# Features as 128 rows plus half a block in the main phase of a ViT tower

## The diff under test

Features 0 to 127 and 64 to 191 now lie as two overlapping blocks of 128 rows. A product over 192 features is one matmul of a whole block and one of the 64 rows left, which lie in rows 0 to 63 or 64 to 127 of the other block; matmuls on the two halves of the rows are issued side by side. Queries and keys of attention come out together as three pieces of 128 rows, and 24 smaller transfers stack them. Biases leave the row of ones: they are added with the copies, by bf16 matmuls or on GpSimd. Expert queries and keys lose their padding; of expert 2 two halves are moved across by two transfers that ScalarE queues, and ScalarE also queues the row of maxima. Row maxima go by four groups of three heads, attention output by three rounds of four. ScalarE applies the norms, GpSimd splits the maxima and adds two biases. Attention output is transposed and projected one step later, in stage DE; banks are regrouped: X two, W two.

```diff
 BANK_USERS (after)
+    "X": b1 b2 b3 b4 (maxn), e1 (fmaxn)        "Y": c1 f1 c2 c3 c4
+    "Z": a2 (qk_sum), d2 (fz_read), p (y_read)
+    "W0": y1 a1 cp v d1 vg f4                  "W1": y1 y2 e2 cp f2 f3 bt f4
...
-                def natural(to, xT, w, width):
-                    for b in range(2):
-                        for half in range(2):
-                            mm = nc.tensor.matmul(to[0:TB, b * width:(b + 1) * width],
-                                                  xT[0:contract(half), half, b * TB:(b + 1) * TB],
-                                                  w[0:contract(half), half, :], start=(half == 0), stop=(half == 1))
-                def widths(to, xT, w, at, m):
-                    for half in range(2):
-                        mm = nc.tensor.matmul(to, w[0:contract(half), half, at:at + m], xT[0:contract(half), half, :],
-                                              start=(half == 0), stop=(half == 1))
+                def whole_part(to, rows, stationary, moving, start):
+                    k = main_of(rows)                    # 1 for rows 0 to 63, else 0
+                    return mm_add(to, stationary[k], moving[k], start=start)
+                def side_part(to, rows, stationary, moving):
+                    k = 1 - main_of(rows)
+                    return mm_add(to, stationary[k][rows], moving[k][rows], stop=True)
+                def two_blocks(xT, w, done):
+                    for b, rows in enumerate((LOW, HIGH)):
+                        whole_part(W[0:TB, b, 0:D], rows, block_rows(xT, b), w, True)
+                    for b, rows in enumerate((LOW, HIGH)):
+                        side_part(W[0:TB, b, 0:D], rows, block_rows(xT, b), w).then_inc(sem[done], 1)
+                def project(st, xT, w, wide, width, first_wait, done, done_wide, bias):
...
+                    sides = (LOW, LOW, HIGH)
+                    for c in range(3):
+                        whole_part(to[c], sides[c], weights[c], x, c in (0, 2))
+                    st.wait_bank(pe, sem, "W0", first_wait)
+                    tokens = [W[0:TB, 0, b * width:(b + 1) * width] for b in range(2)]
+                    for b in range(2):
+                        whole_part(tokens[b], HIGH, block_rows(xT, b), wide, b == 0)
+                    if bias:
+                        for b in range(2):
+                            mm_add(tokens[b], ones16[:, :], fvgb16[:, :])
+                    side_part(to[0], sides[0], weights[0], x)
+                    side_part(to[2], sides[2], weights[2], x).then_inc(sem[done], 1)
+                    side_part(to[1], sides[1], weights[1], x).then_inc(sem[done], 1)
+                    for b in range(2):
+                        side_part(tokens[b], HIGH, block_rows(xT, b), wide).then_inc(sem[done_wide], 1)
...
-                def p_group(st, g):
+                def p_round(st, r):
+                    if r == 0:
+                        st.wait_bank(pe, sem, "Z", "p")
+                    wait_ready(pe, st, "cmasked", C, 2 * r + 4)
+                    bank, at = r // 2, (r % 2) * T
+                    for b in range(2):
+                        for i in range(4):
+                            h = 4 * r + i
+                            pb, col = PLACE[h % 3][b]
+                            mm = mm_add(Z[32 * i:32 * i + 2 * HD, bank, at + b * TB:at + T], vaug[:, k, b, h, :],
+                                        probs[:, h // 3, pb, col:col + T - b * TB], start=(b == 0), stop=(b == 1))
...
 order of TensorE in a step
-    b1 e2 a1 f1 a2 c1 d1 b2 c2 f2 p1 c3 b3 p2 c4 f3 p3 d2 p4 f4 b4 y1 e1 y2 e1_rest cp
+    y1 b1 c1 y2 a1 b2 e2 f1 cp a2 c2 b3 f2 d1 c3 b4 f3 d2 c4 bt p1 p2 f4 p3 e1
 order of ScalarE in a step
-    fmT xnT exp_f v,q_hi exp_c1 xn2T k_hi exp_c2 exp_c3 mids exp_c4 combT values_f sums_out qk_f mT ynT gate
+    exp_c1 ynT xnT fmT exp_f gate v exp_c2 norm2 highs xn2T exp_c3 mids combT norm1 qk_f,across values_f mT exp_c4 gate sums_out
```

More of the change, by code:

```diff
@@ L230, in vit_tower, with packed @@
         init = semaphore("init")
[L231 to L237, removed]
+        INITS = 7
+        def packed(name):
+            both = tables[:, CT[name]].rearrange("p (k n) -> p k n", k=2)
+            return both[:, 0, :], both[:, 1, :]
+        wqk, wv, wproj, fqk, fvg, wp = (packed(name) for name in PACKED)
+        rel = tables[:, CT["rel"]]
         ident = w128[:, C128["ident"]]
@@ L263, in vit_tower @@
         corner_out = semaphore("corner_out")
-        h_in = [semaphore(f"h_in{k}") for k in range(QUAD)]
+        h_in = [semaphore(f"h_in{k}") for k in range(2)]
+        hr_in = [semaphore(f"hr_in{k}") for k in range(2)]
+        across_in = [semaphore(f"across_in{k}") for k in range(2)]
+        pb_ps = semaphore("pb_ps")
         stack_in = [semaphore(f"stack_in{k}") for k in range(QUAD)]
@@ L420, in _ @@
                     nc.vector.memset(mhalf[:, :], -0.5).then_inc(consts_ready, 1)
+                    both = tables[:, CT["wqk"]].rearrange("p (k n) -> p k n", k=2)
+                    for queries in (slice(0, MAIN), slice(2 * MAIN, 2 * MAIN + ED)):
+                        nc.vector.tensor_scalar(both[:, :, queries], both[:, :, queries], HD ** -0.5, None, ALU.mult
+                                                ).then_inc(consts_ready, 1)
+                    nc.vector.tensor_tensor(qkbias[:, :], w128[:, C128["qkb"]], w128[:, C128["qks"]], ALU.mult
+                                            ).then_inc(consts_ready, 1)
@@ new lines, in _ @@
+                    dve.wait_ge(consts_ready, 16)
+                    for n in range(PARTS):
+                        one = w128[0:PARTS, C128["ident"].start + n:C128["ident"].start + n + 1]
+                        if n == 0:
+                            nc.vector.tensor_scalar(fvgb16[:, :], split16[:, 0, :], one, None, ALU.mult
+                                                    ).then_inc(consts_ready, 1)
+                        else:
+                            dve.wait_ge(consts_ready, 16 + n)
+                            nc.vector.scalar_tensor_tensor(out=fvgb16[:, :], in0=split16[:, n, :], scalar=one,
+                                                           in1=fvgb16[:, :], op0=ALU.mult, op1=ALU.add
+                                                           ).then_inc(consts_ready, 1)
@@ L422, in _ @@
+                    dve.wait_ge(pb_ps, 2)
+                    for b in range(2):
+                        nc.vector.tensor_tensor(projbias[:, b, :], W[0:TB, 0, 0:D], w128[0:TB, C128["projb"]][:, 0:D],
+                                                ALU.add).then_inc(consts_ready, 1)
                 @block.gpsimd
                 def _(pool):
-                    ones = [t[DH:DH + 1, :, :] for t in (xnT, xn2T, ynT, combT)]
-                    ones += [kstack[STACK:STACK + PARTS, :, :, :], vaug[:, :, :, :, HD:2 * HD], vf[:, :, :, :, ED:ED + 1]]
@@ L516, in _, with tokens, load_hr, stacks @@
             def _(sp):
+                def tokens(st, stage):
+                    return h_dram[st.image(stage)].rearrange("(b g) c d -> (g c) b d", b=2)
                 def load_h(st):
[L519 to L522, removed]
+                    k = st.slot(NEXT, 2)
+                    wait_ready(sp, st, "xn_ready", NEXT, back=2)
+                    sp.dma_start(ha[:, k], tokens(st, NEXT)).then_inc(h_in[k], 16)
+                def load_hr(st):
+                    k = st.slot(C, 2)
+                    wait_ready(sp, st, "h2_ready", C, back=2)
+                    sp.dma_start(hr[:, k], tokens(st, C)).then_inc(hr_in[k], 16)
+                def stacks(st):
+                    k, j = st.slot(A, QUAD), st.slot(A, 2)
+                    wait_ready(sp, st, "st_ps", A, back=QUAD)
+                    wait_ready(sp, st, "qk_lo", A)
+                    for b, (qpart, kpart) in enumerate(zip((0, 0, 0, 1, 1, 2), (0, 1, 2, 0, 1, 0))):
+                        rows = slice(b * HD, (b + 1) * HD)
+                        for stack, part, eight, four in ((qstack, qpart, slice(0, T), slice(0, ED)),
+                                                         (kstack, kpart, slice(T, 2 * T), slice(ED, 128))):
+                            sp.dma_start(stack[rows, k, 0:8], parts[:, j, part, eight]).then_inc(stack_in[k], 16)
+                            sp.dma_start(stack[rows, k, 8:HEADS], parts[four, j, part, 2 * T:3 * T]
+                                         ).then_inc(stack_in[k], 16)
+                def store(st):
+                    k = st.slot(F, 2)
+                    wait_ready(sp, st, "res_ready", F)
+                    sp.dma_start(out[st.image(F)].rearrange("(b p) d -> p b d", b=2), res[:, k]
+                                 ).then_inc(res_out[k], 16)
                 load_h(Step(0, -1))
@@ L527, in _ @@
                         load_h(st)
+                    if st.active(C):
+                        load_hr(st)
                     if st.active(A):
[L531 to L540, removed]
-                    if st.active(F):
```

(166 more changed lines are left out.)

740 lines of the change are left out of this document (397 added, 343 removed).

## The program it belongs to

```python
h = tokens(x) @ W + b                       # 64 x 196 x 192, five shifted copies folded in
a = layernorm(h)
q, k, v = split(a @ w_attn + b_attn)        # 12 heads of 16
s = (q * 16 ** -0.5) @ (k + rel).T          # causal
h = h + softmax(s) @ v @ w_proj + b_proj
a = layernorm(h)
gate = top-2 weights of softmax(relu(a @ Wg1 + bg1) @ Wg2 + bg2)
q, k = split(a @ Wqk + bqk)                 # 3 experts of 64; expert 0 convolves q over the tokens
y[e] = softmax(causal(q[e] @ k[e].T / 8)) @ (a @ Wv[e] + bv[e])
h = h + concat(gate[e] * y[e]) @ Wp + bp
```

## Where the time went without the edit

| what | value |
|---|---|
| median of three runs | 2082.96 us |
| the profiled execution, its span | 2079.17 us, 2077.1 us |
| PE busy | 1924.9 us (93%) |
| PEld busy | 1726.1 us (83%) |
| DVE, ACT, POOL busy | 1421.9, 774.2, 594.2 us |
| chain that ended last | PE 81%, issue 4%, ACT 2%, DVE 1% |
| stack transfers, issue to landing | 2.6 us |

### Profiler output for the unedited kernel

How to read it: one execution, slowest core, us unless ns; L and a number is a source line. 1 busy time by engine, 2 the same in 40 slices (tenths; PEclk the granted TensorE clock), 3 DMA queues, 4 the chain that set the end, 5 groups by cost and what they waited for, 6 DMA issues and landing times.

```text
span 2077.1 us, 48511 instructions
## 1 busy us (share of the span) xinstructions
PE 1924.9 (93%) x16688; PEld 1726.1 (83%) x16688; DVE 1421.9 (68%) x4631; ACT 774.2 (37%) x1921; POOL 594.2 (29%) x1550
## 2 busy tenths in 40 slices
PE   7999389999898989898989989898989899999997
PEld 7999368888787878787878878787878788888876
DVE  7211258888686868686877868686868777788743
ACT  0000134444343444343444434344434344444431
POOL 2000123333232333232333323233323233333320
PEclk9999689999999999999999999999999999999977
DMA  7777111111111111111111111111111111111100
GB/s 279 251 250 243 48 42 45 47 48 48 35 48 49 48 41 48 34 49 49 48 49 41 47 35 48 49 48 40 48 35 49 49 48 49 38 48 48 44 15 9
DMA packets 135650, 134.49 MB, mean 65 GB/s; under 512 B 18961, under 2 KB 130321, under 8 KB 131217
## 3 DMA queue, kind: packets, MB, share of 16 engines
q1 hardware_dynamic: 121266, 121.61, 20.0%
q10 hardware_dynamic: 14144, 9.64, 1.4%
HBM read 53.21 MB, written 19.27 MB: 35 GB/s over the span
## 4 chain that ended last, share of the span: by engine, by line
PE 81%; issue 4%; ACT 2%; DVE 1%; SPq 1%; POOL 0%; DMA 0%; POOLq 0%; DVEq 0%
PE X L623 15%; PE Y L639 11%; PE X L615 10%; PE W L615 9%; PE X L633 8%; PE Z L730 8%; PE X L629 5%; PE W L667 5%; PE W L607 5%; PE Z L740 2%; PE Y L633 2%; ACT ynT L865 1%; PE Z L804 1%; SPq L535 0%; SPq L539 0%
## 5 line engine op out<-in xcount | busy, mean ns | idle before, releaser
L558 POOL TENSOR_TENSOR rstd<-vare,mhalf 98x2 f32<-98x2 f32 x128 | 88.1, 689 | 1034.3 <-DVE vare L1008 1034.3
L879 ACT ACTIVATE probs<-Y 98x490 f32<-98x490 f32 (+1 forms) x512 | 246.6, 535 | 209.8 <-PE Y L639 209.8
L1030 DVE TENSOR_REDUCE mx<-X 98x4 f32<-98x784 f32 x192 | 186.5, 971 | 176.0 <-PE X L633 173.3
L567 POOL TENSOR_TENSOR hold<-mhalf 98x1 f32<-98x1 f32 x640 | 143.1, 224 | 404.7 <-ACT probs L879 354.5
L569 POOL TENSOR_SCALAR_AFFINE_SELECT probs<-probs 98x294 f32<-98x294 f32 x512 | 227.2, 444 | 0.0
L629 PE MATMUL X<-maskn,ident 98*98 98x196 bf16 (+3 forms) x768 | 131.7, 278 | 88.9 <-issue 63.8
L730 PE MATMUL Z<-probs,vaug 98*32 98x196 f32 (+1 forms) x3072 | 186.4, 299 | 3.2 <-POOL probs L569 3.2
L623 PE MATMUL X<-xnT,w 97*96 97x196 f32 (+1 forms) x1024 | 184.9, 333 | 0.0
L623 PEld LDWEIGHTS X<-xnT,w 97*96 97x96 f32 (+1 forms) x1024 | 169.8, 166 | 4.8
L633 PEld LDWEIGHTS X<-kstack,qstack 96*98 96x98 bf16 x1536 | 130.9, 132 | 44.6 <-issue 35.2
L730 PEld LDWEIGHTS Z<-probs,vaug 98*32 98x32 f32 x3072 | 113.6, 111 | 57.8 <-issue 20.4
(11 more groups left out here) (127 smaller groups left out, 3787.4 us busy)
## 6 DMA issues: line engine op xcount, KB each, us to landing
qstack<-qparts SPq DMA_DIRECT2D x384, 73.5 KB, 2.6
kstack<-kparts SPq DMA_DIRECT2D x384, 73.5 KB, 2.6
xts<-xt SPq DMA_DIRECT2D x24, 1152.0 KB, 5.4
ha<-h_tokens SPq DMA_DIRECT2D x64, 147.0 KB
out<-res SPq DMA_DIRECT2D x64, 147.0 KB
h_tokens<-hos ACTq DMA_DIRECT2D x96, 96.0 KB, 3.7
xts<-xe SPq DMA_DIRECT2D x8, 1152.0 KB, 5.6
wraw<-wtok SPq DMA_DIRECT2D x5, 576.0 KB, 6.1
```

Source lines behind the costliest of these rows:

```text
L567: nc.gpsimd.tensor_tensor(hold[:, n:n + 1], mhalf[:, 0:1], mhalf[:, 1:2], ALU.subtract)
L879: nc.scalar.activation(probs[:, g, bank, 0:USED[bank]], Y[0:TB, bank, 0:USED[bank]], ACT.Exp).then_inc(sem["cexp"], 1)
L1030: nc.vector.tensor_reduce(mx[:, 1, 4 * g:4 * g + 4].rearrange("p (a b) -> p a b", a=2), X[0:TB, 0:2, 0:2 * T].rearrange("p a (h j) -> p a ...
```

## Timing with the edit

The edit cost 28.1% of the run time.

The kernel after takes 2666.82 us (median of 4 runs, 2657.29 to 2675.38), the one before 2081.97 us beside it: a ratio of 1.281, with a 95% interval of 1.276 to 1.286. It is 28% slower, where 10% faster was forecast. Medians here are over all runs of a kernel, while ratios and intervals leave out runs more than 1.5% above the fastest of their kernel, so the two can differ by a few tenths of a per cent.

The account below looks back on a forecast made before the run. The prediction took TensorE to bound the main phase: 5.1 us a step saved, less 1.5 to 2 us of new waits, net 3.3. With 10 us more setup, 2083 - 64 x 3.3 + 10 gave about 1875; predicted 1870 us, range 1760 to 1980.

Parts of the forecast that it names:

- The step of the prediction that failed: Main phase: TensorE sets the pace, busy 259.5 of 272 us; VectorE 207, ScalarE 119, GpSimd 87 leave room beside it.
- TensorE's own saving: TensorE's work in a main-phase step: 5.1 us less, so TensorE alone would need about 21 us a step.
- the q/k/v projection: TensorE: 12 products in 1.55 + 2.83 us become about 8 product times, minus 1.4 us a step.
- the second projection: TensorE: 2.27 us and four wider products lose about 0.7 us after the bias matmuls.
- an output projection: TensorE: each goes from 1.55 us for four products to three product times, minus 0.8 us for both.
- the expert softmax's scores: TensorE: expert scores drop zero-padded keys, 1.68 us becomes about 0.9, twice, minus 1.5 us.
- Attention output: TensorE: three rounds of four heads rather than four of three, at 0.71 us a round, minus 0.7 us.
- the half blocks run side by side: TensorE, q/k/v projection: five half products share the array two by two, beside five whole ones, about 8 product times.
- The way to a slower kernel that the prediction named: Half blocks don't overlap, about 1 us of gain left; one-step chain stretches step to 27.5 us: about 2170 us; slower, chance 0.08.
- The waits: Chain from attention output to expert scores, in one step across five engines: 1.5 to 2 us of new TensorE waits.
- VectorE and GpSimd: Beside TensorE: VectorE loses about 4 us of its 20, GpSimd gains about 5 us and stays under the step.
- the sum, 2083 - 64 x 3.3 + 10: Whole time: net 3.3 us saved in each of 64 steps, setup grown by some 10 us, about 1875 us.

## Review

### Why the prediction was wrong

**The main cause is the number of transfers that SyncE, the engine that queues them, issues.** The change stacks queries and keys by 24 transfers an image instead of 12, all behind the last of their bf16 parts; each takes 0.64 us to issue, 15 us in a row. Scores, parts, 24 issues and landing form a loop from one image to the next of 18.3 + 15.0 + 2.0 us, so the step went from 26.14 to 35.38 us: 9.24 x 64 is 591 us, and 585 were measured. In the kernel before the same loop was 15.5 us from the scores to the first issue, 7.0 to the last, 2.5 to its landing and 1.2 of slack. The issues thus grew by 8.0 us and the way from the scores to the parts by 2.8. With 12 of the 24 left out (heads 8 to 11 then use the rows of heads 0 to 3) the kernel took 2099.7 us instead of 2666.8; with the old kernel's twelve transfers split in two, and nothing else, it took 2717.1 instead of 2081.

**The step of the prediction that failed** is its list of what could hold a step: it set VectorE, ScalarE and GpSimd beside TensorE, found room, and concluded that work taken off TensorE shortens the step. SyncE's queue was never priced, though the change doubles its transfers. The trace of before had the price: six issues in 3.81 us, the last transfer landing 1.2 us ahead of the scores that need it. That TensorE's products follow one another without idle time was true of the step that the prediction read, and a second loop stood right beside it.

The Trainium skill, DMA: Bandwidth & Descriptors, section "Issuing engines are not separate DMA queues", says that the time a sequencer takes to initiate a DMA is usually small relative to the DMA itself. Here it isn't: one issue holds the queue for 0.60 us, against 1.9 to 2.2 us from its start to the landing, and while landings overlap, issues stand in a row: 15 us for 24 of them, with the DMA engines at 16%. The page's other rule ("Rules for kernel authors"), to coalesce many small transfers into one large, fits what the runs show.

**The clock added to it, and the prediction had put it at nothing.** In the steady stretch the granted clock fell from 0.97 to 0.79 as TensorE stood still for about 7.5 us a step; after such a wait the same six score matmuls took 0.94 us rather than 0.55. That lengthens the very stretch from the scores to the next parts. Much of the fall goes with the wait: over the whole execution the clock was 0.95 before and 0.85 with the old transfers split, where TensorE waits for the stacks for 8.6 us a step on the mean; it was 0.80 in the kernel after and 0.905 with half its transfers. Why the rebuilt kernel stays lower than the old one, with the long wait and without it, no run here shows.

**TensorE's own saving was forecast at 5.1 us a step and is 3.0 at the higher clock.** By the rows of the kernel with twelve transfers left out and the others issued as each part is made: the q/k/v projection went from 4.05 to 3.02 us (1.0 saved, 1.4 forecast), the second projection from 3.72 to 3.48 (0.2, not 0.7), an output projection from 1.35 to 1.33 (nothing, not 0.4), the expert softmax's scores from 1.61 to 1.01 (0.6, not 0.75). Attention output was about right: four rounds of 0.64 became 1.14 + 0.63 us, 0.8 saved against 0.7. What the sum left out is a pause at each switch between whole blocks and half blocks. The weight loads of an output projection in that kernel, and of the projection that follows, show it:

```profile
1013.60 0.57 PEld L777 LDWEIGHTS W<-tables,ynT 128*98 128x98 f32 x4
1014.42 0.25 PEld L777 LDWEIGHTS W<-tables,ynT 64*98 64x98 f32 x4 [0.25 <-issue]
1014.92 0.96 PEld L777 LDWEIGHTS Z<-xnT,tables 128*128 128x128 f32 x6 [0.25 <-issue]
```

The weight loads stand idle for 0.25 us before the half blocks and again behind them. The products overlap part of that: the group takes 1.33 us where three product times would be 1.0, so the two pauses cost just the third of a microsecond that one product time fewer was to save. The Trainium skill, TensorEngine Tiling (Array Packing), section "Key Properties", says that changing the tiling mode drains TensorE; the trace agrees, at 0.25 us a change in this group.

**That the half blocks run side by side was right.** In the q/k/v projection the five half products take 1.18 us (from 1016.77 to the next product at 1017.95), with a pause at either end; at the 0.33 us that one takes they would need 1.65 in a row. The way to a slower kernel that the prediction named, halves that don't overlap, did not happen.

**The waits were forecast at 1.5 to 2 us a step, for the long chain of stage DE (second norm, expert projection, expert scores); they came to about that size on the mean, but mostly for something else.** With the queue out of the way (twelve transfers left out, the others issued as each part is made) TensorE waits in every step 1.56 us for GpSimd's split of the row maxima, and in some steps 1.05 for its masks of the attention probabilities and up to 0.8 for VectorE's maxima: 3.4 us where all of them meet. On the mean it is idle 2.9 us a step, 1.5 more than in the kernel before. The other half of the 3.0 us goes with the clock, 0.90 against 0.97: on the mean TensorE's busy time is only 1.5 us a step shorter than before. So nothing was left: 2087.9 us against 2080.9. With the transpose of the maxima placed one round later and the last softmax group ahead of their copy, the first wait is 0.39 us, the clock 0.94, and the kernel takes 1975.9 us, 5% faster than before. So about half of the forecast gain was in the rebuilt step, once the queue and the order were out of the way; that figure is for a kernel whose scores leave out four heads, and the full one with as few transfers was not tried.

**VectorE and GpSimd** were judged rightly as not full: 50% and 36% busy in the stretch. Over the run GpSimd gained 295 us, 4.6 a step where about 5 were forecast; VectorE lost 139 us, 2.2 a step rather than 4. But GpSimd's place in the order, not its sum, made TensorE wait. A small slip in the sum, 2083 - 64 x 3.3 + 10, which is 1882 and not 1875, changes nothing.

### What to carry to other kernels

Price the issuing queue like an engine: count the transfers of a step, multiply by the issue time in the trace (0.64 us here), and see how far ahead of its reader the last one lands; 1.2 us of slack is no room for twelve more. When a change takes load off the busiest engine, look for loops through the other queues that are almost as long, since they set the new time. And put a switch of array shape into the price of packed products: in these rows half blocks paid where five stood together (1.0 us saved), and not in a group of two whole and two half products.

### What the runs showed of the hardware

- An issue on SyncE's queue cost about the same for 24.5 KB as for 49 or 73.5 KB: 0.60 us for the small and the larger transfers after, 0.64 from one to the next before (3.81 / 6). Splitting a transfer by rows, with 8 destination rows each, made it 0.71. The bytes don't set it: in the kernel before the issue of a 147 KB load of an image took 0.35 us and that of the 13.8 KB of row maxima 0.77.
- VectorE's maximum of 98x12 pairs took 2.01 us in the kernel after (the median of 64; the shortest took 0.17), where operations on 98x6 nearby took 0.16 to 0.35 us. In the step shown it ended at 1033.68, just after GpSimd's 128x588 subtraction at 1033.65. Why they end together was not tested.
